# A mixture-of-experts block: expert answers scattered to their tokens' places instead of gathered from blocks

## What was changed

A routed row is one column wider (193 instead of 192). The added column 0 holds the place of this choice of this token in the list of all answers (2 x token + choice), minus the number of all places (32,768), so that a row that was only cleared holds 0. GpSimd writes that column with an iota in front of the scatters: first for all first choices of an image, which are then sent, and, once the wait on `sent` says that they have landed, again for the second choices. In the expert part VectorE turns the column of a loaded block into row numbers (`answer_place`; rows that hold no token go to a spare area), and GpSimd scatters the block's answers with four indirect DMAs, one for each tile of 128 rows, to `expert_rows`, which is now laid out by token and choice. The store of a block by SyncE is gone. A unit's answers are fetched by SyncE with one plain load of 768 KB in place of 8 gathers.

```diff
@@ tensors @@
+    RW = C + 1
+    PLACES = 2 * B * N
-    routed = nc.dram_tensor("routed_rows", [NBLK * BANK, C], F32, kind="Internal").ap()
-    answers = nc.dram_tensor("expert_rows", [NBLK * BANK, C], F32, kind="Internal").ap()
+    routed = nc.dram_tensor("routed_rows", [NBLK * BANK, RW], F32, kind="Internal").ap()
+    answers = nc.dram_tensor("expert_rows", [PLACES + 2 * BANK, C], F32, kind="Internal").ap()
...
-        xhat2_at = [at("xhat2_0", [P, NC, C], F32, R + 16 * K)]
+        xhat2_at = [at("xhat2_0", [P, NC, RW], F32, R + 16 * K)]
...
-        xgt = [sb(f"xgt{n}", [P, TPC, 2 * P]) for n in range(3)]
+        xgt = [sb(f"xgt{n}", [P, TPC, 1 + 2 * P]) for n in range(3)]
+        answer_place = [sb(f"answer_place{n}", [P, TPC], U32) for n in range(4)]
+        filler = sb("filler", [P, TPC])
...
+        ANSWERED = 16 * TPC
@@ sync @@
             def load_block(r):
                 if r >= 3:
                     sp.wait_ge(xT_ps, 2 * (r - 2))
+                    sp.wait_ge(place_sb, r - 2)
                 rows = block_rows_of(routed, r).rearrange("(p k) c -> p k c", k=TPC)
-                sp.dma_start(xgt[r % 3][:, :, 0:C], rows).then_inc(xgt_ld[r % 3], 16)
-                sp.dma_start(xgt[r % 3][:, :, C:2 * P], rows[:, :, P:C]).then_inc(xgt_ld[r % 3], 16)
-
-            def store_block(r):
-
-                sp.wait_ge(yrow_sb, 2 * (r + 1))
-                if r >= 2:
-                    sp.wait_ge(yrow_st[r % 2], 16 * (r // 2))
-                sp.dma_start(block_rows_of(answers, r).rearrange("(p k) c -> p k c", k=TPC),
-                             y_sb2[r % 2][:, :, :]).then_inc(yrow_st[r % 2], 16)
+                sp.dma_start(xgt[r % 3][:, :, 0:RW], rows).then_inc(xgt_ld[r % 3], 16)
+                sp.dma_start(xgt[r % 3][:, :, RW:1 + 2 * P], rows[:, :, 1 + P:RW]).then_inc(xgt_ld[r % 3], 16)
 
             def load_tokens(u):
                 i, c = UNITS[u]
                 if u >= 2:
                     sp.wait_ge(outT_ps, 2 * (u - 1))
                 sp.dma_start(tt_sb[u % 2][:, :, :], tokens[i, :, TPC * c:TPC * (c + 1), :]).then_inc(tt_ld[u % 2], 16)
+
+            def load_answers(u):
+
+                i, c = UNITS[u]
+                stored = max(last_opened(i), FRONT - 1)
+                for n in range(2):
+                    sp.wait_ge(yrow_st[n], ANSWERED * ((stored + 2 - n) // 2))
+                if u >= 2:
+                    sp.wait_ge(comb, 2 * TPC * (u - 1))
+                first = 2 * (N * i + BANK * c)
+                sp.dma_start(got[u % 2][:, :, :, :], answers[first:first + 2 * BANK, :].rearrange(
+                    "(k p a) c -> p k a c", p=P, a=2)).then_inc(got_ld[u % 2], 16)
 
             def store_output(u):
                 i, c = UNITS[u]
...
                     load_weights(r + 1)
                 if r + 1 in UNIT_OF:
                     load_tokens(UNIT_OF[r + 1])
-                if r:
-                    store_block(r - 1)
+                    load_answers(UNIT_OF[r + 1])
                 if r - 1 in UNIT_OF:
                     store_output(UNIT_OF[r - 1])
                 if r + 2 == EARLY:
                     sp.wait_ge(sent, SENT * B)
                 if 1 <= r and r + 2 < NBLK:
                     load_block(r + 2)
-            store_block(NBLK - 1)
             for u in range(len(UNITS)):
                 if finish_block(u) >= NBLK:
                     load_tokens(u)
+            for u in range(len(UNITS)):
+                if finish_block(u) >= NBLK:
+                    load_answers(u)
             for u in range(len(UNITS)):
                 if finish_block(u) >= NBLK - 1:
                     store_output(u)
             for n in range(2):
                 sp.wait_ge(out_st[n], 32 * len(UNITS) // 2)
             for n in range(2):
-                sp.wait_ge(yrow_st[n], 16 * ((NBLK + 1 - n) // 2))
+                sp.wait_ge(yrow_st[n], ANSWERED * ((NBLK + 1 - n) // 2))
 
 
         @block.gpsimd
...
             g.memset(last_blk[:, :], 0.0)
             g.memset(total_b[:, :], 0.0)
             g.iota(opens[:, :], [[BANK, NBLK // 2]], base=0, channel_multiplier=0, allow_small_or_imprecise_dtypes=True)
+            g.iota(unused_place[:, :, :], [[BANK, 2], [1, TPC]], base=0, channel_multiplier=TPC,
+                   allow_small_or_imprecise_dtypes=True)
             g.memset(keep_q[:, :], 0.0).then_inc(setup_pool, 1)
             pool.wait_ge(setup_pool, 5)
             for m in (ident, ident_bf):
...
                     split_first(qc - 3, 1)
                     split_second(qc - 3)
 
-            def send(i, first, end):
-
-                pool.wait_ge(xhat2_sb, NC * i + end)
-                if first == 0:
+            def answer_ids(i, a, first, end):
+
+                pool.wait_ge(sent, SENT * i + 16 * end * a)
+                g.iota(rows_of(i)[:, first:end, 0:1], [[2 * P, end - first], [1, 1]],
+                       base=2 * (N * i + P * first) + a - PLACES, channel_multiplier=2,
+                       allow_small_or_imprecise_dtypes=True).then_inc(ids_sb, 1)
+
+            def send(i, a, first, end):
+
+                if (a, first) == (0, 0):
+                    pool.wait_ge(xhat2_sb, NC * (i + 1))
                     pool.wait_ge(slot_sb, i + 1)
                     pool.wait_ge(cleared, 16 * (last_opened(i) + 1))
+                    answer_ids(i, 0, 0, NC)
+                if a and first in (0, NC - 2):
+                    answer_ids(i, 1, first, NC - 2 if first == 0 else NC)
+                pool.wait_ge(ids_sb, 3 * i + (1 + (first >= NC - 2) if a else 0) + 1)
                 for k in range(first, end):
-                    for a in range(2):
-                        col = NC * i + k
-                        g.indirect_dma_start(routed[:, :], bass.IndirectOffsetOnAxis(ap=slot[:, a, col:col + 1], axis=0),
-                                             rows_of(i)[:, k, :], None).then_inc(sent, 16)
+                    col = NC * i + k
+                    g.indirect_dma_start(routed[:, :], bass.IndirectOffsetOnAxis(ap=slot[:, a, col:col + 1], axis=0),
+                                         rows_of(i)[:, k, :], None).then_inc(sent, 16)
 
             def output_bias(i, j):
                 ch = slice(TPC * j, TPC * (j + 1))
...
             for i in range(B):
                 unpad_image(pool, i)
                 if i:
-                    send(i - 1, 0, 3)
+                    send(i - 1, 0, 0, 6)
                 token_rstd(i, 0)
                 if i:
-                    send(i - 1, 3, 5)
+                    send(i - 1, 1, 0, 2)
+                    send(i - 1, 0, 6, NC)
                 token_rstd(i, 1)
                 if i:
-                    send(i - 1, 5, 6)
+                    send(i - 1, 1, 2, 4)
                 pool.wait_ge(qk_hi, NQ * i + PAIR_GROUPS)
                 for j in range(2):
                     load_queries(g, 0, j, 0, QKh)
...
                 for j in range(2):
                     load_queries(g, 0, j, 1, QKl)
                 if i:
-                    send(i - 1, 6, NC)
+                    send(i - 1, 1, 4, 6)
+                    send(i - 1, 1, 6, NC)
                 output_bias(i, 0)
                 for qc in range(NC):
                     inverse_wide(i, qc)
...
                 g.tensor_copy(bcur[r % 2][:, :], wb_all[:, bass.ds(expert, 1), :].rearrange("p e f -> p (e f)")
                               ).then_inc(bcur_sb, 1)
 
-            def fetch(u):
-
-                i, c = UNITS[u]
-                last = last_opened(i)
-                done = max(last, FRONT - 1)
-                for n in range(2):
-                    pool.wait_ge(yrow_st[n], 16 * ((done + 2 - n) // 2))
-                if u >= 2:
-                    pool.wait_ge(comb, 2 * TPC * (u - 1))
-                for kk in range(TPC):
-                    for a in range(2):
-                        col = NC * i + TPC * c + kk
-                        g.indirect_dma_start(got[u % 2][:, kk, a, :], None, answers[0:BANK * (last + 1), :],
-                                             bass.IndirectOffsetOnAxis(ap=slot[:, a, col:col + 1], axis=0)
-                                             ).then_inc(got_ld[u % 2], 16)
+            def return_answers(r):
+
+                pool.wait_ge(place_sb, r + 1)
+                for tt in range(TPC):
+                    if tt % 2 == 0:
+                        pool.wait_ge(yrow_sb, 2 * r + tt // 2 + 1)
+                    g.indirect_dma_start(answers[:, :],
+                                         bass.IndirectOffsetOnAxis(ap=answer_place[r % 4][:, tt:tt + 1], axis=0),
+                                         y_sb2[r % 2][:, tt, :], None).then_inc(yrow_st[r % 2], 16)
 
             pool.wait_ge(w_ld["bias"], 32)
             pool.wait_ge(front_sb, 1)
             for r in range(2):
                 copy_biases(r)
             token_rstd2(B - 1, 1)
-            for r in range(2, EARLY - 2):
-                copy_biases(r)
-            send(B - 1, 0, 4)
```

(58 more changed lines are left out.)

## The program it belongs to

```python
def _L1_ffn_ref(x, gate_w, gate_b, w1, b1, w2, b2):      # x: [16, 1024, 192], 4 experts, HID 768
    scores = jnp.einsum('bsd,de->bse', x, gate_w) + gate_b
    probs = jax.nn.softmax(scores, axis=-1)
    topk_vals, topk_idx = jax.lax.top_k(probs, 2)
    mask = jnp.sum(jax.nn.one_hot(topk_idx, 4, dtype=probs.dtype), axis=-2)
    masked = probs * mask
    masked = masked / (jnp.sum(masked, axis=-1, keepdims=True) + 1e-09)
    h = jax.nn.gelu(jnp.einsum('bsd,edh->ebsh', x, w1) + b1[:, None, None, :], approximate=False)
    y = jnp.einsum('ebsh,ehd->ebsd', h, w2) + b2[:, None, None, :]
    return jnp.einsum('bse,ebsd->bsd', masked, y)
...
t = t + _L1_attn_ref(_ln_t(t), ...)
t = t + _L1_ffn_ref(_ln_t(t), ...)
```

## The kernel as it stood

| | us |
|---|---|
| median of three runs (lowest, highest) | 3303.53 (3299.89, 3303.65) |
| the profiled execution | 3302.62 |
| its span | 3300.7 |
| PE busy | 3073.1 (93%) |
| VectorE (DVE) busy | 2204.8 (67%) |
| ScalarE (ACT) busy | 1874.2 (57%) |
| GpSimd (POOL) busy | 876.1 (27%) |
| granted TensorE clock, mean | 0.989 |
| routed scatters (line 817), 256, GpSimd busy | 254.2 |
| answer gathers (line 878), 256, GpSimd busy | 257.0 |

### Profiler output for the unedited kernel

How to read it: one execution, slowest core, us unless ns; L and a number is a source line. 1 busy time by engine, 2 the same in 40 slices (tenths; PEclk the granted TensorE clock), 3 DMA queues, 4 the chain that set the end, 5 groups by cost and what they waited for, 6 DMA issues and landing times.

```text
span 3300.7 us, 72525 instructions
## 1 busy us (share of the span) xinstructions
PE 3073.1 (93%) x26642; PEld 2348.8 (71%) x26642; DVE 2204.8 (67%) x5632; ACT 1874.2 (57%) x3996; POOL 876.1 (27%) x1142
## 2 busy tenths in 40 slices
PE   4999999999999999999999999989999999999995
PEld 1667667666666666766766667668888888888884
DVE  3777677677776777767767777666565555555553
ACT  0547466475574654746647547465555555555553
POOL 2122303303123032230330312352133233233233
PEclk9999999999999999999999999999999999999997
DMA  7546445464464544644545446345577677677673
GB/s 179 138 114 179 124 113 152 119 157 121 125 161 114 146 130 111 182 121 115 150 123 154 121 125 172 97 137 175 176 232 218 206 216 222 201 218 214 207 218 117
DMA packets 256517, 519.83 MB, mean 157 GB/s; under 512 B 70919, under 2 KB 161991, under 8 KB 246521
## 3 DMA queue, kind: packets, MB, share of 16 engines
q1 hardware_dynamic: 222878, 453.58, 49.2%
q0 software_dynamic: 29184, 59.81, 6.0%
q10 hardware_dynamic: 4107, 1.81, 0.3%
HBM read 242.82 MB, written 117.71 MB: 109 GB/s over the span
## 4 chain that ended last, share of the span: by engine, by line
PE 67%; DVE 14%; issue 10%; ACT 3%; POOL 2%; DMA 2%; SPq 1%; DVEq 0%; ACTq 0%; POOLq 0%
PE ps L2043 13%; PE ps L1856 9%; PE ps L2059 9%; PE ps L1721 5%; PE ps L1844 5%; PE ps L2064 5%; PE ps L1805 3%; PE ps L1878 3%; PE ps L1813 2%; PE ps L1888 2%; PE ps L2019 2%; ACT p_sb L1544 2%; DVE minus_max L1095 1%; PE ps L1896 1%; PE ps L1906 1%
## 5 line engine op out<-in xcount | busy, mean ns | idle before, releaser
L1095 DVE TENSOR_REDUCE minus_max<-ps 128x1 f32<-128x128 f32 (+7 forms) x768 | 571.8, 750 | 241.3 <-PE ps L1846 232.1
L1544 ACT ACTIVATE p_sb<-ps,minus_max 128x128 f32<-128x128 f32 (+7 forms) x768 | 570.1, 742 | 40.8 <-DVE minus_max L1095 37.4
L1856 PE MATMUL ps<-ident,p_sb 128*128 128x128 f32 x3456 | 531.7, 279 | 44.3 <-ACT p_sb L1544 18.4
L1429 DVE TENSOR_TENSOR g_lo<-g,g_hi 128x512 fp32r<-128x512 f32 x402 | 282.4, 703 | 361.9 <-ACT g_hi L1667 361.9
L1666 ACT ACTIVATE g<-ps,bcur 128x512 f32<-128x512 f32 x402 | 277.0, 689 | 433.1 <-PE ps L2043 428.0
L1558 ACT ACTIVATE PT<-ps 128x512 f32<-128x512 f32 (+3 forms) x768 | 397.3, 517 | 133.3 <-PE ps L1856 124.3
L1856 PEld LDWEIGHTS ps<-ident,p_sb 128*128 128x128 f32 x3456 | 370.8, 141 | 99.7 <-ACT p_sb L1544 37.2
L2059 PE MATMUL ps<-w_all,g_hi 128*128 x1608 | 436.7, 352 | 1.7 <-DVE y_rows L1453 1.6
L1844 PE MATMUL ps<-KS,QS 96*128 96x512 f32 (+3 forms) x1152 | 392.9, 400 | 21.6 <-ACT p_sb L1544 19.5
L1721 PE MATMUL ps<-ring,wconv 125*32 125x512 f32 (+1 forms) x3072 | 358.1, 604 | 18.2 <-DMA ring<-padded_scratch 17.5
L817 POOL DMA_INDIRECT routed_rows<-xhat,slot x256 | 254.2, 993 | 349.8 <-issue 347.2
(11 more groups left out here) (293 smaller groups left out, 5467.1 us busy)
## 6 DMA issues: line engine op xcount, KB each, us to landing
ring<-padded_scratch SPq DMA_DIRECT2D x576, 204.0 KB
cur<-w_all SPq DMA_DIRECT2D x65, 1536.0 KB, 7.1
routed_rows<-zero_rows SPq DMA_DIRECT2D x67, 384.0 KB, 5.1
xgt<-routed_rows SPq DMA_DIRECT2D x67, 384.0 KB, 4.2
expert_rows<-y_rows SPq DMA_DIRECT2D x67, 384.0 KB, 3.0
padded_scratch<-xpad SPq DMA_DIRECT2D x32, 435.0 KB, 3.6
x_sb<-x SPq DMA_DIRECT2D x16, 768.0 KB, 5.4
KS<-QKh SPq DMA_DIRECT2D x128, 96.0 KB
```

What stands on the lines that cost most here:

```text
L1095: v.tensor_reduce(nmx[:, qc, h:h + 1], score_place(n), AX, ALU.max, negate=True).then_inc(mx_sb, 1)
L1429: v.tensor_tensor(g_lo[:, n % 2, :], g32[:, n % 2, :], g_hi[:, n % 2, :].bitcast(F32), ALU.subtract).then_inc(lo_sb, 1)
L1544: a.activation(p_sb[n % NP][:, 0:P * (qc + 1)], score_place(n), ACT.Exp, bias=nmx[:, qc, h:h + 1], accum_out=ls[:, qc, h:h + 1]).then_inc( ...
L1856: last = t.transpose(bank(pass_bank(piece))[:, P * k:P * (k + 1)], p_sb[n % NP][:, P * (k0 + k):P * (k0 + k + 1)], ident[:, :])
```

## Expected

The prediction took TensorE, busy 942.63 of 950 us in the expert stretch, as the bound. From 3303.5 us it took 13 for the tail and added 2 for the image heads: 3292.5 us, range 3285 to 3313.

## Timing with the edit

New time over old: 0.9982, so close to no change.

The changed kernel takes 3296.21 us (median of 22 runs, 3291.24 to 3302.21); the kernel before, run beside it, takes 3301.81 us (22 runs, 3295.13 to 3308.31). The ratio is 0.9982, 95% interval 0.9976 to 0.9989: 0.18% faster, 5.6 us by the medians. The profiled execution of the changed kernel took 3299.76 us, 3.6 us above its median, with a span of 3297.9 us; so the spans of the two traced executions lie only 2.8 us apart.

What follows compares the result with a forecast made beforehand.

Steps and rivals of the forecast that it cites:

- within 0.2%: Whole kernel: time within 0.2% of the kernel before, chance 0.19.
- the one it held likeliest: Whole kernel: faster than the kernel before by over 0.2%, chance 0.62.
- The tail: After the last block: four scatters and two plain loads replace 16 gathers; span ends at 3287, gain about 13 us.
- The 58 blocks from 8 to 66: Expert stretch, 2300 to 3250 us: same bytes moved, two small VectorE operations a block added; no change in time expected.
- The image heads: GpSimd queue at each image's head: iota and scatter waits mostly hide under `rstd`; costs 1 to 2 us over 15 images.
- the strongest way to a slower kernel: Image heads: scatters land 5 us after issue, TensorE loses about 2.3 us in each of 15 images; 35 - 13, 3325 us.

Runs made afterwards that it cites:

- its variant: The kernel before with TensorE reading the expert number into its register once for all 67 blocks; 3294.03 us (10 runs), ratio 0.998.

## Review

### Why the prediction held in direction and range, and which step of it failed

The prediction said 3292.5 us with a range of 3285 to 3313 and a gain of about 11 us; measured were 3296.21 us and a gain of 5.6 us (ratio 0.9982, 0.9976 to 0.9989). The gain is half of what was forecast, and with 0.18% it falls into the case "within 0.2%", to which the prediction gave a chance of 0.19, and not into the one it held likeliest. The time looks closer than the gain, as the prediction started from a median of three runs that was 1.7 us above that of 22. Its main cause holds: the 16 gathers behind the last block are gone, which shortens the tail by 14.4 us. What it missed is that the rest of the expert part gives more than half of that back, most of it through a register load on TensorE's queue.

- **The tail, forecast as 13 us.** The prediction read that 16 gathers of 0.95 us with 0.3 us between them, and the landing of the last, stood between the last block and the output. From VectorE's last additions to the end of the span the kernel before takes 38.2 us (38.7 in a second trace) and the changed one 23.8 us: 14.4 us. Before, that is 3.3 us to store the answers, 25.8 us until the last gather has landed and 9.1 us of combining and output; after, it is 6.4, 4.6 and 12.7 us. With only the last two half images' answers gathered again, that piece took 41.5 us and the kernel 3312.2 us, 16.0 us more than the changed kernel; the tail is the gain. That the sum came out near is in part luck, as two terms were off in opposite directions: two plain loads of 768 KB together landed in 4.6 us, not 8, and combining and output took 12.7 us from there, not 9.6, since both half images arrive together and are combined one after the other.
- **The 58 blocks from 8 to 66, forecast as nothing.** This step failed, and it is the one that counts. They take 901.9 to 902.6 us in three traces with the change against 896.0 and 893.9 us in two of the kernel before, 7.3 us more by the means. The prediction took TensorE's 99% as proof that only work on TensorE counts, and compared numbers of DMAs and bytes. What grew was in TensorE's own queue: the load of the expert number into a register at each block's start. In the changed kernel it leaves 0.25 us of TensorE idle per block. Its mean is 1.07 to 1.15 us at the two blocks of every four at whose start gathers are in flight before, and 1.25 us there after the change, which took the gathers away. With the register read once in place of 67 times (all blocks then use the second weights of one expert, work of the same size), the stretch is 887.9 us after and 886.1 us before (one trace each). So all but 1.8 of the 7.3 us go through the register load; that much is shown. By the medians the change then gains 12.3 us (3281.73 against 3294.03 us, 4 and 10 runs) instead of 5.6. That the gathers are what shortens the load is not shown in the same way. It rests on their coming together: with gathers in flight 19 of 30 loads took less than 1.15 us (21 of 30 in a second trace), without them none of 28, and in the changed kernel one of 58; with all gathers put back short loads returned, in a kernel that was slower throughout. How gathers would do it stays open. Nor was the cause of the 1.8 us tried; the two VectorE operations a block are one candidate.
- **The start of the expert part, not in the prediction.** It said what GpSimd does ahead of an image's attention, but not what it does after the last image, where the scatters of two blocks' answers stand between the sends of routed rows. The load of block 5 starts when the last of them has landed, TensorE waits 2.0 us for it, and blocks 0 to 5 take 80.1 us against 78.1 and 79.0 us before. With the sends put first this wait went, and another one of 4.5 us came, for an answer buffer that wasn't free: the kernel took 3303.67 us.
- **The image heads, forecast as 1 to 2 us, and the strongest way to a slower kernel (35 us).** At the head itself this held, though the slower case was priced from a misread row. It took scatters to land 5 us behind their issue "as the last gather did", but the row it read is the fifteenth of the 16 gathers; the last starts at 3288.96 and lands at 3291.57, 1.7 us after the end of its record. In the changed kernel's GpSimd timeline the sixth scatter starts at 1309.57, `rstd` at 1311.68, and the iota that needs all six landed starts at 1312.81, with no idle time, so they had landed within 2.3 us of the end of the sixth record; the second `rstd` still waits 0.49 us for VectorE (1.08 us before):

```profile
1309.57 0.96 POOL L841 DMA_INDIRECT routed_rows<-xhat,slot  x1 [0.30 <-issue]
1311.68 1.04 POOL L767 TENSOR_TENSOR rstd<-rstd,minus_half 128x4 f32<-128x4 f32 x1 [1.16 <-DVE rstd L1074]
1312.81 0.17 POOL L825 IOTA xhat<- 128x6 f32 x1
1313.27 1.14 POOL L841 DMA_INDIRECT routed_rows<-xhat,slot  x1 [0.29 <-POOL xhat L825]
...
1318.70 1.04 POOL L767 TENSOR_TENSOR rstd<-rstd,minus_half 128x4 f32<-128x4 f32 x1 [0.49 <-DVE rstd L1074]
```

  From the last `PT` copy of one image to the first of the next it takes 59.86 us (median of 14) after and 59.95 us before, so even the 0.1 us an image of the forecast isn't seen there.
- **The sum.** -14.4 in the tail, +7.3 in the blocks and +1.5 at their start make -5.6, as the medians say. That they meet so closely is chance, for the stage of the 16 images as a whole, in which the forecast 1 to 2 us would lie, is not in this sum and stays open: 2088.3, 2084.7 and 2083.7 us in three traces of the kernel before and its variant, 2090.8, 2092.8, 2086.5, 2090.0 and 2086.2 us in five with the change. Means are 3.7 us apart and the ranges overlap. The differences are single gaps of 1 to 2.3 us on TensorE in front of which the profile shows no releaser, at few places (one, some 868 us into the stage, in every trace, the others not in all). Whether the change makes more of them isn't settled.

The Trainium skill's page "Perfetto Trace Analysis", section "DMA Instruction — SWDGE (GPSIMD)", says that the record of a GpSimd DMA ends when its descriptors are written, not when the data has moved. The traces agree: the last gather's record ended at 3289.90 us and its data landed at 3291.57 us, and the last scatter's record ended at 3279.17 and the scatter landed at 3280.52.

### What to carry to other kernels

A chain of small DMAs that one queue issues behind the last piece of work costs their number times the issue time, and the standstills in between (here 16 x 1.25 us, and 25.5 us from the first gather's start to the last one's landing), and plain loads in place order take it away (4.6 us); but with the scatter that this needs on the same queue, gathers no longer fit beside it (with scatters and all gathers on GpSimd the kernel took 3445.19 us, and ScalarE waited 104.8 us for biases that GpSimd copies behind them). Where the bottleneck engine is 99% busy, look also at what its queue does besides matmuls, here a register load once a block, and don't trust the engine named for a gap that ends right behind such a load. In a chain of waits, check which DMA of a row a landing belongs to: here one row too early made a landing of 2.6 us look like more than 5. When two queues are coupled by buffers, moving one group of DMAs ahead of another moves the wait: read who is next to need a buffer before changing the order.

### What the hardware showed that was not expected

- A register load from SBUF on TensorE's queue takes 0.30 us in some blocks and 1.24 us (median) in most. It was 0.30 us in the two cases where no copy of the next weights (1536 KB, SBUF to SBUF) had just been issued, the last block and block 4 of the changed kernel. At block 42 of the changed kernel, where the copy was issued 1.67 us ahead of the load in place of 1.97 us, it was 0.98 us. That the copy is the cause was not tried. The Trainium skill's page "DMA: Bandwidth & Descriptors", section "Latency and other measured facts", puts a floor of about 600 ns under such a load; the shortest here took 297 ns, and the measurement decides.
- With gathers in flight the same load took less than 1.15 us in 40 of 60 cases of two traces, and 1.2 us or more in 15. The shorter loads were worth about 5.5 us in this kernel (7.3 us between the stretches of the two kernels, less the 1.8 us that stay with a single load).
- A gather and a scatter of 128 rows of 768 bytes land soon after the end of their record: 1.7 us for the last gather of the kernel before, 1.4 us for the last scatter of the changed one.
- GpSimd stands still for some 2 to 6 us within a row of indirect DMAs, with no releaser in the profile: 2.2 us after the seventh and 2.6 us after the fifteenth of the 16 gathers at the end of the kernel before, 5.66 us before the last of eight gathers in the kernel with all gathers put back.
